# A four-block graph network on one core: 13 of 56 gather columns by TensorE in three layers

## The edit

`PICKS` goes from 12 to 13, so `POOLED` goes from 44 to 43 in layers 1, 3 and 4: GpSimd issues one indirect DMA less in each chunk and TensorE makes one pick more, with its show, diagonal, one-hot, choose and add-up. Since 13 is odd, the two-buffer rotation goes over from one chunk to the next: the buffer is `(b * PICKS + r) % 2`, with b the parity of the chunk, instead of `r % 2`. The slots in which the segment work stands are unchanged.

```diff
--- before.py
+++ after.py
@@ -50,7 +50,7 @@
 RW = 34
 TAKES = 5
 HC = 14
-PICKS = 12
+PICKS = 13
 POOLED = JC - PICKS
 WAYS, LOW = 7, 14
 GROUPS = ((0, 32), (32, 64), (64, 88), (88, 100))
@@ -639,10 +639,10 @@
                                scale=high_of[:, slice(q, q + 1) if isinstance(q, int) else bass.ds(q, 1)]
                                ).then_inc(sem(f"diagonal{k}"), 1)
 
-            def show_chunk(k, c, then=None):
+            def show_chunk(k, b, c, then=None):
 
                 for r in range(PICKS):
-                    show_diagonal(k, c * PICKS + r + 2, r % 2)
+                    show_diagonal(k, c * PICKS + r + 2, (b * PICKS + r) % 2)
                     if r == 4 and then:
                         then()
 
@@ -686,7 +686,7 @@
                 act.activation(weights[b], scales[:, b], ACT.Exp).then_inc(sem("weights_ready"), 1)
 
             def body1(i, b, c):
-                show_chunk(1, c, None if isinstance(c, int) and c == 0 else lambda: exponentials(1 - b, c - 1))
+                show_chunk(1, b, c, None if isinstance(c, int) and c == 0 else lambda: exponentials(1 - b, c - 1))
             chunks(act, body1)
             exponentials(1, NCH - 1)
             act.wait_ge(sem("row_logits"), 1)
@@ -770,7 +770,7 @@
             act.wait_ge(sem("picks_ready"), 2)
             show_diagonal(3, 0, 0)
             show_diagonal(3, 1, 1)
-            chunks(act, lambda i, b, c: show_chunk(3, c))
+            chunks(act, lambda i, b, c: show_chunk(3, b, c))
 
 
             for s in range(NT // G + 1):
@@ -788,7 +788,7 @@
             act.wait_ge(sem("picks_ready"), 3)
             show_diagonal(4, 0, 0)
             show_diagonal(4, 1, 1)
-            chunks(act, lambda i, b, c: show_chunk(4, c))
+            chunks(act, lambda i, b, c: show_chunk(4, b, c))
 
 
         @block.tensor
@@ -899,8 +899,9 @@
 
                 def body(i, b, c):
                     for r in range(PICKS):
-                        pick(k, c * PICKS + r, r % 2)
-                        show(k, c * PICKS + r + 2, r % 2)
+                        odd = (b * PICKS + r) % 2
+                        pick(k, c * PICKS + r, odd)
+                        show(k, c * PICKS + r + 2, odd)
                 chunks(pe, body)
             pick_layer(1, 1)
 
@@ -1285,7 +1286,7 @@
 
             def choose(k, b, c, r, w):
 
-                q, n, odd = c * PICKS + r, LOW * table_w[k], r % 2
+                q, n, odd = c * PICKS + r, LOW * table_w[k], (b * PICKS + r) % 2
                 dve.wait_ge(sem(f"picked{k}"), q + 1)
                 if r == 0:
                     dve.wait_ge(sem(f"low_hot{k}"), c + 1)
@@ -1313,7 +1314,7 @@
                        ).then_inc(sem(f"low_hot{k}"), 1)
                     for r in range(PICKS):
                         line = choose(k, b, c, r, w)
-                        one_hot(k, c * PICKS + r + 2, r % 2)
+                        one_hot(k, c * PICKS + r + 2, (b * PICKS + r) % 2)
                         add_up(k, b, c, r, w, line)
                         if r in slots and not (isinstance(c, int) and c == 0):
                             part(i if b == 1 else i - 1, 1 - b, c - 1, slots.index(r))
```

## The program it belongs to

```python
def setup_inputs(seed=0):
    ...
    x = -0.0009044 + 1 * jax.random.normal(..., (12500, 32), jnp.float32)
    src = jax.random.randint(..., (200000,), 0, 12500, jnp.int32)
    dst = jnp.minimum((12500 * jax.random.uniform(..., (200000,)) ** 2.0).astype(jnp.int32), 99999)
    ...   # edges sorted by dst

def _L1_gnn_ref(h, attn_w, src, dst):
    s_src = h @ attn_w[:d]
    s_dst = h @ attn_w[d:]
    e = s_src[src] + s_dst[dst]
    e = jnp.where(e >= 0, e, LEAKY_SLOPE * e)
    m = jax.ops.segment_max(e, dst, num_segments=N)
    ex = jnp.exp(e - m[dst])
    denom = jax.ops.segment_sum(ex, dst, num_segments=N)
    alpha = ex / denom[dst]
    return jax.ops.segment_sum(h[src] * alpha[:, None], dst, num_segments=N)

def gcn_conv(x, W, b, row, col, n_nodes):
    xw = x @ W
    ...
    norm = dinv[row] * dinv[col]
    msgs = norm[:, None] * xw[row]
    return jax.ops.segment_sum(msgs, col, num_segments=n_nodes) + b

    edge_index = jnp.stack([src, dst])
    h = jnp.maximum(_layernorm(x, axis=-1), 0.0)
    x = x + _L0_gnn_ref(h, edge_index, edge_attr_32, ...)   # edge MLP, segment max
    h = jnp.maximum(_layernorm(x, axis=-1), 0.0)
    x = x + _L1_gnn_ref(h, L1_gnn_attn_w, src, dst)
    h = jnp.maximum(_layernorm(x, axis=-1), 0.0)
    x = x + _L2_gnn_ref(h, src, dst, edge_attr_3, edge_attr_10, edge_weight, ...)   # tensor product per edge
    h = jnp.maximum(_layernorm(x, axis=-1), 0.0)
    x = x + _L3_gnn_ref(h, edge_index, ...)   # two gcn_conv, self loops, relu
    return x
```

## The kernel as it stood

| | |
|---|---|
| time before, median of 3 | 11380.73 us (11374.08 to 11383.29) |
| profiled execution, its own time | 11376.16 us |
| its span in the trace | 11374.2 us |
| PE busy | 8394.7 us (74%) |
| PEld busy | 4707.8 us (41%) |
| DVE busy | 7519.7 us (66%) |
| ACT busy | 3534.0 us (31%) |
| POOL busy | 8100.6 us (71%) |
| chain that ended last | POOL 45%; issue 21%; DVE 16%; PE 12%; ACT 5%; DMA 1% |

### Profiler output for the unedited kernel

The page is one execution under the profiler, slowest core; times in us unless marked ns, Lnnn a source line. Parts: engine busy times, 40 slices in busy tenths (PEclk is TensorE's granted clock), DMA queues, the critical chain, the costliest instruction groups (busy, mean ns, idle before and its releaser), DMA issues.

```text
span 11374.2 us, 144441 instructions
## 1 busy us (share of the span) xinstructions
PE 8394.7 (74%) x44782; PEld 4707.8 (41%) x44782; DVE 7519.7 (66%) x12934; ACT 3534.0 (31%) x11347; POOL 8100.6 (71%) x8042
## 2 busy tenths in 40 slices
PE   2279999719999922666666666662999996999993
PEld 2245555405555511333333333331555553555552
DVE  9622233137777743999999999995766662666663
ACT  0034333200000002777777777772000001100000
POOL 6777777577777767776767767665777775777776
PEclk9976566559999966999999999996999996999996
DMA  3145454211111111111111111101111110111111
GB/s 129 16 54 69 56 67 62 35 22 32 32 32 32 33 38 24 24 31 25 25 31 24 31 25 25 31 18 26 30 30 30 33 30 22 33 30 31 32 30 27
DMA packets 903857, 399.99 MB, mean 35 GB/s; under 512 B 749673, under 2 KB 874230, under 8 KB 903149
## 3 DMA queue, kind: packets, MB, share of 16 engines
q1 hardware_dynamic: 658730, 269.24, 10.9%
q0 software_dynamic: 244672, 125.53, 7.8%
HBM read 224.25 MB, written 169.99 MB: 35 GB/s over the span
## 4 chain that ended last, share of the span: by engine, by line
POOL 45%; issue 21%; DVE 16%; PE 12%; ACT 5%; DMA 1%; DVEq 1%; ACTq 0%; POOLq 0%; SPq 0%
POOL zin L482 25%; POOL ea L482 6%; PE psum L890 6%; ACT prod L745 4%; POOL fetched L482 4%; DVE prod L1496 3%; DVE att L1506 3%; DVE fetched L1506 3%; PE psum L948 3%; POOL spread L487 3%; POOL dst_rows L482 2%; POOL att L482 2%; POOL qtemp L482 2%; DVE zout L1162 2%; DVE zin L1187 1%
## 5 line engine op out<-in xcount | busy, mean ns | idle before, releaser
L482 POOL DMA_INDIRECT zin<-table,idx x5264 | 5151.4, 979 | 1645.6 <-issue 1524.3
L890 PE MATMUL psum<-zin,dst_rows 128*128 128x448 bf16 (+1 forms) x21168 | 4317.2, 360 | 244.5 <-DVE dst_rows L1282 243.7
L890 PEld LDWEIGHTS psum<-zin,dst_rows 128*128 128x128 bf16 x21168 | 2077.9, 98 | 2146.2 <-DVE dst_rows L1282 257.4
L948 PE MATMUL psum<-wz,tz 128*128 128x400 bf16 x6272 | 1474.9, 362 | 1135.2 <-DVE prod L1496 1132.9
L638 ACT ACTIVATE dst_rows<-ident,rest 128x128 f32<-128x128 f32 x1014 | 407.0, 402 | 4150.7 <-PE psum L881 4131.4
L948 PEld LDWEIGHTS psum<-wz,tz 128*128 128x128 bf16 x6272 | 595.1, 104 | 1754.2 <-DVE prod L1496 1264.3
L1293 DVE TENSOR_TENSOR hid<-psum,dst_rows 128x448 f32<-128x448 f32 (+1 forms) x1008 | 629.6, 625 | 1025.5 <-PE psum L890 1022.5
L745 ACT ACTIVATE prod<-psum,hid 128x48 f32<-128x48 f32 x6272 | 1257.2, 390 | 102.5 <-PE psum L953 82.4
L1496 DVE TENSOR_TENSOR prod<-psum,hid 128x768 f32<-128x768 f32 x1176 | 1081.6, 947 | 222.3 <-ACT hid L755 187.7
L1282 DVE TENSOR_TENSOR dst_rows<-psum,part_row 128x896 bf16<-128x896 f32 x1014 | 1095.2, 1080 | 1.6 <-PE psum L881 1.6
L605 ACT ACTIVATE tz<-psum 128x512 bf16<-128x512 bf16 (+4 forms) x1205 | 854.7, 755 | 742.3 <-PE psum L856 399.2
(11 more groups left out here) (268 smaller groups left out, 8044.0 us busy)
## 6 DMA issues: line engine op xcount, KB each, us to landing
rows<-zout SPq DMA_DIRECT2D x112, 896.0 KB
zin<-table,idx POOLq DMA_INDIRECT x5264
rows<-zout SPq DMA_DIRECT2D x28, 952.0 KB
spread<-ea SPq DMA_DIRECT2D x33, 784.0 KB
zin<-in_a SPq DMA_DIRECT2D x28, 896.0 KB
zin<-spread SPq DMA_DIRECT2D x28, 896.0 KB
dst_rows<-spread SPq DMA_DIRECT2D x28, 896.0 KB
ea<-table,src_idx POOLq DMA_INDIRECT x728
```

The costliest lines, as they stand in the source:

```text
L482: return pool.indirect_dma_start(out=dst, out_offset=None, in_=src, in_offset=bass.IndirectOffsetOnAxis(ap=index, axis=0))
L890: ins = pe.matmul(picked_p[odd][:, 0:n], hot_rows[odd][:, way, :], thirds(k)[third][:, way, :], start=(way == 0 and third == 0), stop=(way ...
L948: ins = pe.matmul(y[:, place[j], 1, 0:NB], rows_[1 + r], wz[q][:, NA + r * NB:NA + (r + 1) * NB], start=(r == 0 and q == 0), stop=(r == 1 ...
```

## Forecast, written ahead of the run

GpSimd's indirect DMAs were taken to bound layers 1, 3 and 4 before the change, TensorE's picks after it. Terms of +89, +10 and +10 us made +109 us, so 11489 us, range 11460 to 11512 us.

## On the chip

| | before | after |
|---|---|---|
| time, median, both kernels on the same chip | 11382.01 us | 11470.83 us (11467.57 to 11488.12) |
| profiled execution, its own time | 11376.16 us | 11470.28 us |
| its span | 11374.2 us | 11468.5 us |

A forecast was written before the change was run, and what follows sets the result against it.

The forecast's parts named there:

- In layer 1 TensorE needs 13 x 4.43 us and becomes the bound: Layer 1: TensorE's 13 picks need 57.6 us a chunk against GpSimd's 53.7 us; the layer's term is +89 us.
- In layers 3 and 4 TensorE is just above GpSimd's new pace: Layers 3 and 4: TensorE needs 54.5 us a chunk, GpSimd 53.7 us after the change.
- TensorE starts later than GpSimd, a lag that VectorE's waits for gathers hid: Gather layers: TensorE starts behind GpSimd, which the wait hid so far; no separate size given.
- The saved gathers are worth nothing: Layers 1, 3 and 4: GpSimd drops 1.25 us a chunk to 53.7 us, below TensorE's need.
- The terms for layers 3 and 4: Last end-of-chunk copy later by 10 us in each: 9483 against 9473.2 us, and 11235 against 11225.9 us.
- the fixed parts stay: Between layers: fixed parts were taken as unchanged, adding nothing to the +109 us.
- The forecast's strongest way to the other side: Layers 1, 3, 4: picks have slack, TensorE stays under 53.7 us a chunk; 35 us less each, 11276 us; chance of faster 0.03.

## Afterwards

### Why the prediction was right

**The main cause.** Before the change GpSimd set the pace of three gather layers and TensorE had little room behind it: 53.2 us of picks (12, each the fetch of one column by 21 matmuls) in a chunk of 55.0 us in layer 1, 50.3 us in layers 3 and 4. One pick more is 4.43 or 4.19 us, several times GpSimd's 1.25 us for the gather it replaces. In layer 1 TensorE's chunk became 57.7 us, and the layer grew from 1553.0 to 1641.1 us, 88.1 of the 94.3 us of the profiled difference. That it is TensorE's matmul time was shown by taking it away: with two of the 21 matmuls of each pick left out and all other work kept, the kernel took 11284.9 us, faster than before the change (11376.5 us beside it). It was shown by adding to it too: with 14 picks layer 1 grew by another 124.7 us, 28 picks of 4.45 us. A second limit stands close behind: with the two matmuls left out, layer 1 still took 53.7 us a chunk where its picks alone are 52.4, and the chain went through VectorE for the rest. It costs nothing at 57.7 us.

**"In layer 1 TensorE needs 13 x 4.43 us and becomes the bound": right.** Two end-of-chunk copies (one a chunk, when VectorE has finished the segment work of the chunk before) in VectorE's timeline after the change, with a pick from TensorE's timeline (start, length, engine, line):

```profile
3021.11 0.18 DVE L1335 COPY carry<-zout 128x33 f32<-128x33 f32 x1
...
3078.82 0.18 DVE L1335 COPY carry<-zout 128x33 f32<-128x33 f32 x1
...
3023.84 4.38 PE L890 MATMUL psum<-zin,dst_rows 128*128 128x476 bf16 x21
3028.06 0.38 PE L881 MATMUL psum<-dst_rows 128*128 128x128 f32 x2
3028.28 1.97 PE L890 MATMUL psum<-zin,dst_rows 128*128 128x476 bf16 x9
```

The chunk is 57.71 us, 13 x 4.44. A pick runs from 3023.84 to 3028.28 us with no gap: 21 matmuls of 476 columns in 4.22 us, 201 ns each, and a broadcast in 0.22 us. The Trainium skill, page "TensorE: Matmul & The Clock Gate", section "Back-to-back issue gap", gives columns / 2.4 + 2.5 ns at the full clock as the gap of an isolated matmul, an estimate of 200.8 ns here; the trace agrees with that, though in a stream. For a stream of weight loads and matmuls the same section has about 131 ns at 512 columns; the trace measured 201 ns at 476 in a stream that never stopped, and the measurement decides.

**"In layers 3 and 4 TensorE is just above GpSimd's new pace": right.** Ten chunks of layer 3 after the change:

```profile
L1335 DVE COPY carry<-zout x11: 180/181/424, 8653.7 to 9198.8; 128x32 f32<-128x32 f32 x11
```

That is 54.51 us a chunk, with GpSimd's 43 gathers at 53.8. Before the change two copies of the same layer stand at 8546.67 and 8601.76 us, 55.09 apart. Yet the layer got 7 us longer.

**"TensorE starts later than GpSimd, a lag that VectorE's waits for gathers hid": right, and it is what turned layers 3 and 4 from a small gain to a small loss.** The first six end-of-chunk copies of layer 3 before the change:

```profile
L1334 DVE COPY carry<-zout x6: 180/213/351, 8025.2 to 8276.8; 128x32 f32<-128x32 f32 x6
```

They are 50.3 us apart, 12 x 4.19: TensorE ran at its own pace, not GpSimd's, and used its spare 4.7 us a chunk to make up its late start. With 13 picks it has nothing to spare, so the late start is carried to the end. TensorE's first pick of layer 3, before the change and then after it:

```profile
7942.62 7.00 PE L890 MATMUL psum<-zin,dst_rows 128*128 128x448 bf16 x21 [0.83 <-DVE dst_rows L1282]
...
8022.99 5.69 PE L890 MATMUL psum<-zin,dst_rows 128*128 128x448 bf16 x21 [0.83 <-DVE dst_rows L1283]
```

The first gather started at 7921.0 us before and 8001.6 after, so TensorE starts 21.6 and 21.4 us behind it. Before, the layer is GpSimd's gathers, 1542.4 us, and 9.8 us to the last copy, 1552.2. After, it is the lag of 21.4 us, TensorE's picks, 1527.9 us, and 9.9 us to the last copy, 1559.2. The picks are 14.5 us shorter than the gathers were, and the lag costs 21.4. A layer time of this kind is not chunks times period of the slowest engine, but start lag plus its chunks plus tail.

**The saved gathers are worth nothing: the forecast gave them no gain once TensorE is the bound, and this is shown.** With a 44th gather put back beside the 13 picks, the kernel took 11472.3 us against 11470.8, and each of the three layers stayed within 0.4 us.

**The size.** The forecast was +109 us, and the medians differ by 89. The layers themselves account for 88.1 + 7.0 + 7.7 = 102.8 us of the +109 forecast. The terms for layers 3 and 4, 10 us each, were 2 to 3 us too large (by the forecast's own figures, 11235 less 11225.9, the term of layer 4 is 9): before the first copy the added pick cost 2.7 us and not 4.2 in layer 3, where TensorE's first pick happened to be 1.3 us shorter than before, and from there to the last copy it took 1452.3 us and not the 1454 of the count. The step that did not hold was that the fixed parts stay: the part ahead of layer 1 was 13.1 us shorter and the part with layer 2 5.6 us longer. The change touches neither, but for the index arrays of the picks, which get one column a chunk longer. Over the six profiled kernels of this study the first gather of layer 1 started between 2494.1 and 2522.9 us, with the kernel before near the top at 2519.7. So a difference of 20 us between a sum of rows and two medians can't be read as a mechanism here.

**The forecast's strongest way to the other side did not come:** it was that a pick has slack although TensorE reads as busy all the time, so that all three layers shrink with GpSimd's gathers. But adding a pick lengthened every chunk by the whole 4.4 us once TensorE was the bound.

### What to carry to other kernels

When work is split by count between two engines, compare the price of one unit on each (here 1.25 us against 4.4 us) with the slack of the engine that receives it, in the stage with the least slack; an engine that is busy 53.2 of every 55.0 us beside the bound one, as TensorE was in layer 1, can take over next to nothing. Look at what the waiting does besides: a short wait a chunk may be the room in which a late starter catches up, so filling it to the brim costs the start lag although the period per chunk falls. The split can be chosen by layer, but here 13 was not worth it in any of the three.

### What the runs showed of the hardware that was not expected

- More matmuls at full business did not cost clock: in the stretches read of layers 1, 3 and 4 TensorE was busy 300 of 300 us at a granted clock of 1.00, while before the change it read 0.97 in stretches of layers 3 and 4 with waits in each chunk (TensorE busy 283 to 287 of 300 us).
- GpSimd's indirect DMAs kept their 1.25 us spacing in all six kernels profiled wherever no index load held them up, whatever the other engines did, and after the change they landed in a median of 2.3 us. The Trainium skill, page "DMA: Bandwidth & Descriptors", section "Anatomy of one DMA — SWDGE (gpsimd) path", has about 2.0 us fixed for one such DMA, and the landing time lies 0.3 us above it; the pace of a train of them is the 1.25 us of the trace.
- The part ahead of layer 1, with nearly the same work in all six kernels profiled, ended within a spread of 28.8 us, and its granted clock between 600 and 2100 us read from 0.62 to 0.68. The two do not simply go together: it ended at 2522.9 us with a clock of 0.65, and at 2494.1 us with 0.64. What makes the spread stays open: no run varied it.
